# Expert layer with the combine weights multiplied onto the input of the first product

### What is the reference?

```python
gate_logits = x_flat @ Wg + bg + bias
topk_vals, topk_idx = jax.lax.top_k(gate_logits, TOP_K)      # TOP_K = 2
topk_w = jax.nn.softmax(topk_vals, axis=-1)
combine = (jax.nn.one_hot(topk_idx, NUM_EXPERTS) * topk_w[..., None]).sum(axis=1)
h = jax.nn.relu(jnp.einsum('td,edh->teh', x_flat, W1) + b1)
y = jnp.einsum('teh,ehd->ted', h, W2) + b2
out = jnp.einsum('ted,te->td', y, combine)
```

### What was edited?

The combine weights are spread for both halves by one product of 64 rows into one bank, and banks 4 and 5 alternate by step. VectorE multiplies them onto z (`zw`, four buffers), one operation for each step. The first product takes `zw`; ScalarE's Relu covers both halves in one operation and `down` reads its result `hb` directly. The biases of the first product become row 63 of `w1`: z's feature 63 is overwritten with 1, and row 63 of the weights is subtracted from the other rows, as the features sum to zero. The same is done to the gate's weights without a bias. TensorE now issues `up(k + 1)`, `spread(k + 3)`, `down(k)`. The side work moves to other steps, the preparation of constants moves behind the first eight transposes of the attention stage, and `products(NC - 1)` and `weights(LATE)` move from ahead of the first step to the fifth step of chunk 0. `turn_z(1)` and `normalized(1)` come ahead of the first step. ScalarE's roots for the last chunk move to the sixth step of chunk 0.

```diff
...
+        SIDE = [("z", 0), ("gate", 0), ("rows", 0), ("z", 1)]
+        for c in range(NC):
+            SIDE += [("gate", c + 1)] if c + 1 < NC else []
+            SIDE += [("turned", 0), ("shift", 0)] if c == 0 else [("y", c - 1)]
+            SIDE += [("rows", c + 1), ("turned", c + 1), ("shift", c + 1)] if c + 1 < NC else []
+            SIDE += [("z", c + 2)] if c + 2 < NC else []
+        SIDE += [("y", NC - 1)]
...
             for r in range(2):
-                sp.dma_start(w1[64 * r:64 * r + 64, :, :], A["ew1"].rearrange("e c h -> c e h")).then_inc(small, 16)
-                sp.dma_start(wg2[64 * r:64 * r + 64, r, :], A["wg"]).then_inc(small, 16)
-                sp.dma_start(sel32[32 * r:32 * r + 32, :], A["table"][0:32, T_SEL:T_END]).then_inc(small, 16)
+                rows = slice(64 * r, 64 * r + D - 1)
+                ew1 = A["ew1"].rearrange("e c h -> c e h")
+                sp.dma_start(w1[rows, :, :], ew1[0:D - 1]).then_inc(small, 16)
+                sp.dma_start(w1[64 * r + D - 1:64 * r + D, :, :], A["eb1"].rearrange("h e -> e h")[None, :, :],
+                             allow_slow_non_contiguous=True).then_inc(small, 16)
+                sp.dma_start(w1d[rows, :, :], ew1[D - 1:D].broadcast_to([D - 1, E, HID])).then_inc(small, 16)
+                sp.dma_start(wg2[rows, r, :], A["wg"][0:D - 1]).then_inc(small, 16)
+                sp.dma_start(wgd[rows, r, :], A["wg"][D - 1:D].broadcast_to([D - 1, E])).then_inc(small, 16)
+            sp.dma_start(sel32[:, :], A["table"][0:64, T_SEL:T_END]).then_inc(small, 16)
...
+            def prepared():
...
+                dve.wait_ge(small, 16 * N_SMALL)
+                then(v.tensor_tensor(bgb[:, 0, :], bgb[:, 0, :], bgb[:, 1, :], ALU.add))
+                v.tensor_tensor(w1[:, :, :], w1[:, :, :], w1d[:, :, :], ALU.subtract)
+                v.tensor_tensor(wg2[:, :, :], wg2[:, :, :], wgd[:, :, :], ALU.subtract)
+                for i in range(E):
+                    v.memset(order[:, i:i + 1], float(E - i))
+                v.tensor_copy(idh[:, :], idt[:, :])
+                v.tensor_copy(sel[:, :], sel32[:, :]).then_inc(sel_ok, 1)
...
+                then(v.tensor_tensor(zz[:, c % 2, :, :], zz[:, c % 2, :, :], part, ALU.add))
+                v.memset(zz[:, c % 2, :, D - 1:D], 1.0).then_inc(z_ok, 1)
...
             def weighted(k):
                 dve.wait_ge(wb_mm, k + 1)
-                dve.wait_ge(h_ok, k + 1)
-                if k >= 2:
-                    dve.wait_ge(y_mm, k - 1)
-                for r in range(2):
-                    last = v.tensor_tensor(hw[:, k % 2, r, :], ps[:, 4 + r, :], hb[:, k % 2, r, :], ALU.mult)
-                last.then_inc(hw_ok, 1)
+                if k >= 4:
+                    dve.wait_ge(h_mm, k - 3)
+                v.tensor_tensor(zw[:, k % 4, :], ps[:, 4 + k % 2, :], zt[:, k // E, :], ALU.mult).then_inc(zw_ok, 1)
...
-            products(NC - 1)
-            weights(LATE)
             ranked(0)
             combined(0)
+            normalized(1)
+            for k in range(3):
+                weighted(k)
             for c in range(NC):
                 for i in range(E):
-                    weighted(E * c + i)
+                    k = E * c + i
                     if i == 0 and c >= 1:
                         collected(c - 1)
-                    if i == 0 and c == 0:
-                        grown(0)
-                    if i == 1:
+                    if k + 3 < E * NC:
+                        weighted(k + 3)
+                    if i == 0 and c + 1 < NC:
+                        ranked(c + 1)
+                    if i == 2 and c + 1 < NC:
+                        combined(c + 1)
+                    if i == 3:
                         if c >= 1:
                             finished(c - 1)
                         else:
                             shifted(0)
-                        if c + 1 < NC:
-                            normalized(c + 1)
-                    if i == 3 and c + 1 < NC:
-                        ranked(c + 1)
-                    if i == 4 and c + 1 < NC:
-                        combined(c + 1)
-                    if i == 6 and c + 1 < NC:
-                        grown(c + 1)
+                    if i == 4 and c == 0:
+                        products(NC - 1)
+                        weights(LATE)
+                    if i == 5 and c + 2 < NC:
+                        normalized(c + 2)
+                    if i == 6:
+                        grown(c)
...
             def rows_of_weights(c):
@@ -1329,28 +1345,33 @@
             def hidden(k):
                 act.wait_ge(h_mm, k + 1)
                 if k >= 2:
-                    act.wait_ge(hw_ok, k - 1)
-                for r in range(2):
-                    last = nc.scalar.activation(hb[:, k % 2, r, :], ps[:, 2 * (k % 2) + r, :], ACT.Relu,
-                                                bias=b1[:, k % E:k % E + 1])
-                last.then_inc(h_ok, 1)
+                    act.wait_ge(y_mm, k - 1)
+                bank = 2 * (k % 2)
+                nc.scalar.activation(hb[:, k % 2, :, :], ps[:, bank:bank + 2, :], ACT.Relu).then_inc(h_ok, 1)
             ratio(0)
             rows_of_weights(0)
+            turned(1)
+            hidden(0)
             for c in range(NC):
                 for i in range(E):
-                    hidden(E * c + i)
-                    if i == 0 and c == 0:
+                    k = E * c + i
+                    if k + 1 < E * NC:
+                        hidden(k + 1)
+                    if i == 1 and c == 0:
                         turned_weights(0)
                     if c + 1 < NC:
-                        if i == 3:
-                            turned(c + 1)
+                        if i == 1:
+                            ratio(c + 1)
                         if i == 4:
-                            ratio(c + 1)
-                        if i == 6:
                             rows_of_weights(c + 1)
-                        if i == 7:
+                        if i == 5:
                             turned_weights(c + 1)
+                        if i == 5 and c == 0:
+                            for n in range(2):
+                                root(5 + n, slice(2 + n, 3 + n), LATE)
+                    if i == 7 and c + 2 < NC:
+                        turned(c + 2)
...
             def up(k):
+                pe.wait_ge(zw_ok, k + 1)
                 if k >= 2:
                     pe.wait_ge(h_ok, k - 1)
                 for r in range(2):
                     rows = slice(64 * r, 64 * r + 64)
-                    last = mm(ps[:, 2 * (k % 2) + r, :], w1[rows, k % E, :], zt[rows, k // E, :], start=True, stop=True)
+                    last = mm(ps[:, 2 * (k % 2) + r, :], w1[rows, k % E, :], zw[rows, k % 4, :], start=True, stop=True)
                 last.then_inc(h_mm, 1)
             def spread(k):
                 c, i = k // E, k % E
                 if i == 0:
-                    pe.wait_ge(side_free, side_z(c) + 3)
-                if k >= 1:
-                    pe.wait_ge(hw_ok, k)
-                for r in range(2):
-                    rows = slice(32 * r, 32 * r + 16)
-                    last = mm(ps[:, 4 + r, :], sel[rows, P * i:P * i + P], wth[rows, c % 2, :], start=True, stop=True)
-                last.then_inc(wb_mm, 1)
+                    pe.wait_ge(side_free, freed("rows", c))
+                if k >= 2:
+                    pe.wait_ge(zw_ok, k - 1)
+                mm(ps[:, 4 + k % 2, :], sel[:, P * i:P * i + P], wth[:, c % 2, :], start=True, stop=True).then_inc(wb_mm, 1)
             def down(k):
                 c, i = k // E, k % E
-                pe.wait_ge(hw_ok, k + 1)
+                pe.wait_ge(h_ok, k + 1)
                 if i == 0 and c >= 1:
                     pe.wait_ge(y_ok, c)
                 for r in range(2):
-                    last = mm(ps[64 * r:64 * r + 64, 6, :], w2[:, i, :], hw[:, k % 2, r, :], start=(i == 0), stop=(i == E - 1))
+                    last = mm(ps[64 * r:64 * r + 64, 6, :], w2[:, i, :], hb[:, k % 2, r, :], start=(i == 0), stop=(i == E - 1))
                 last.then_inc(y_mm, 1)
...
             turn_z(0)
             gate(0)
             turn_weights(0)
+            turn_z(1)
+            spread(0)
+            spread(1)
+            up(0)
+            spread(2)
             for c in range(NC):
                 for i in range(E):
                     k = E * c + i
-                    up(k)
-                    spread(k)
-                    if k >= 1:
-                        down(k - 1)
-                    if c == 0 and i == 0:
-                        shift(0)
-                    if c == 0 and i == 1:
-                        shift_out(0)
-                    if c >= 1 and i == 1:
+                    if k + 1 < E * NC:
+                        up(k + 1)
+                    if k + 3 < E * NC:
+                        spread(k + 3)
+                    down(k)
```

(87 more changed lines are left out.)

### What does the profiler show before the change?

One profiled execution on the slowest core, in us unless ns is written; L12 is line 12 of the kernel. 1 busy time (PEld: TensorE's weight loads), 2 busy tenths in 40 slices (PEclk: granted clock), 3 DMA queues, 4 the chain that ended last, 5 costly groups with the idle time before them and its releaser, 6 DMA issues. The chain is left out here.

```text
span 1612.6 us, 45299 instructions
## 1 busy us (share of the span) xinstructions
PE 1389.8 (86%) x20052; PEld 557.5 (35%) x20052; DVE 1014.3 (63%) x1225; ACT 642.9 (40%) x867; POOL 278.8 (17%) x395
## 2 busy tenths in 40 slices
PE   3959989898898998987777269999999999958887
PEld 1614334243342433423422044343433433323232
DVE  2448888888878888875669263425435252367775
ACT  0215444454454443533535043434344344423433
POOL 3615325053160431502300000000000000000000
PEclk9969999999999999987879579999999999969999
DMA  5543646456365563644430311010010100000000
GB/s 87 151 91 104 167 105 190 106 145 167 101 179 124 137 170 91 172 120 110 120 46 9 74 34 26 2 28 1 2 27 2 28 1 1 1 1 7 7 14 13
DMA packets 112729, 119.42 MB, mean 74 GB/s; under 512 B 67844, under 2 KB 96740, under 8 KB 111256
## 3 DMA queue, kind: packets, MB, share of 16 engines
q1 hardware_dynamic: 97176, 78.76, 20.2%
q0 software_dynamic: 15360, 37.77, 8.7%
HBM read 75.44 MB, written 35.80 MB: 69 GB/s over the span
## 5 line engine op out<-in xcount | busy, mean ns | idle before, releaser
L432 ACT ACTIVATE r<-ps 128x2048 f32<-128x2048 f32 x128 | 240.4, 1878 | 298.1 <-PE ps L754 293.7
L553 DVE STREAM_TRANSPOSE rt<-r 128x2048 f32<-128x2048 f32 x128 | 291.4, 2278 | 4.1 <-ACT r L432 2.6
L1301 ACT ACTIVATE e<-ps_tok 128x512 f32<-128x512 f32 x336 | 182.4, 595 | 278.4 <-PE ps_tok L1381 278.4
L1381 PE MATMUL ps_tok<-ft 64*128 64x512 f32 x672 | 190.3, 641 | 0.9 <-DVE ft L1065 0.9
L1397 PE MATMUL ps_tok<-e,f 128*64 128x512 f32 x672 | 181.0, 617 | 0.2 <-ACT e L1301 0.2
L1095 DVE STREAM_TRANSPOSE turned_e<-e 128x1024 f32<-128x1024 f32 x120 | 145.1, 1232 | 55.4 <-ACT e L1301 55.4
L568 DVE STREAM_TRANSPOSE field<-ps 128x1024 f32<-128x1024 f32 x128 | 157.9, 1234 | 26.2 <-PE ps L743 25.0
L754 PE MATMUL ps<-field,tab 24*64 24x512 f32 x2048 | 152.5, 650 | 24.1 <-ACT r L432 19.3
L743 PE MATMUL ps<-zt,tab 48*64 48x192 f32 x2048 | 119.5, 351 | 29.4 <-DVE field L568 14.5
L782 PE MATMUL ps<-rt,gsel 128*32 128x512 f32 x1024 | 137.1, 658 | 4.6 <-DVE qacc L562 3.2
L371 POOL TENSOR_SCALAR wch<-wch,tab 128x384 f32<-128x384 f32 x96 | 120.7, 1258 | 72.9 <-DMA wch<-in_fwt 52.1
(11 more groups left out here) (191 smaller groups left out, 1225.4 us busy)
## 6 DMA issues: line engine op xcount, KB each, us to landing
wch<-in_fwt POOLq DMA_DIRECT2D x96, 192.0 KB, 3.1
wch<-in_fwt POOLq DMA_DIRECT2D x192, 96.0 KB, 3.5
modes_scratch<-zo SPq DMA_DIRECT2D x96, 192.0 KB, 3.3
rs<-new_modes_scratch SPq DMA_DIRECT2D x72, 192.0 KB
new_modes_scratch<-rr SPq DMA_DIRECT2D x24, 432.0 KB
zt<-modes_scratch SPq DMA_DIRECT2D x16, 576.0 KB, 8.9
fi<-f SPq DMA_DIRECT2D x80, 64.0 KB, 2.0
zt<-modes_scratch SPq DMA_DIRECT2D x16, 288.0 KB
```

Of the source, the lines that this page charges most:

```text
L432: nc.scalar.activation(r[:, n % 2, :, :], ps[:, 0:4, :], ACT.Relu).then_inc(r_ok, 1)
L553: v.transpose(rt[:, n % 3, :, :], r[:, n % 2, :, :]).then_inc(rt_ok, 1)
L1301: nc.scalar.activation(e[:, n % 6, 512 * h:512 * h + 512], ps[:, (2 * n + h) % 3, :], ACT.Exp).then_inc(exp_ok, 1)
L1381: mm(ps[:, (2 * n + h) % 3, :], ft[rows, j * P:j * P + P], ft[rows, i0:i0 + 512], start=True, stop=True).then_inc(s_mm, 1)
```

### How long did it take before?

| what | value |
|---|---|
| median of three runs | 1619.62 us (1617.04 to 1621.36) |
| the profiled execution, its own time | 1614.46 us |
| its span, mean granted TensorE clock | 1612.6 us, 0.945 |
| busy TensorE / VectorE / ScalarE | 1389.8 / 1014.3 / 642.9 us |
| first product of an expert (L1478) starts | 1440.93 us |

### Did it help?

The kernel now needs 1.5% less time.

| what | before | after |
|---|---|---|
| median | 1618.91 us (1617.04 to 1621.36, 4 runs) | 1594.87 us (1587.66 to 1601.24, 4 runs) |
| ratio | | 0.9849, 95% interval 0.9803 to 0.9896 |
| span of the profiled execution, clock | 1612.6 us, 0.945 | 1585.4 us, 0.946 |
| from the first turning of z to the end | 186.7 us | 165.6 us |

A forecast was written before the change was run, and what follows sets the result against it. A 28.2 us chunk was taken as 24.2 us of TensorE's work and about 4 us of waits for VectorE's product. Terms 27 + 2 - 4 - 2 - 2 = 21 us less gave 1599 us, range 1590 to 1609.

The forecast's parts named there:

- The chunk came out as forecast: Full chunk of eight expert steps: expected near 23.6 us where it was 28.2, over six chunks 27 us less.
- TensorE's saving: Each full chunk: one spreading product in place of two was to save TensorE 0.8 us a chunk.
- Its step for the saving: Start of spreading to start of `down`: 0.32 us with two spreading products, estimated about 0.22 with one.
- All waits were put down to the weighted product: Full chunk: about 4 us of TensorE waits read as waiting for VectorE's product between the two matrix products.
- The lead it put: Expert steps: each step was to gain one to two steps of lead over VectorE.
- The start: Ahead of the first step: 2 us gained at the gate's result, first `down` about 4 us later behind the weights.
- Freeing VectorE for the gate's result: Ahead of the first step: VectorE picks up the gate's result late, working for the last chunk; moving that gives 2 us.
- The second z: Start: first `up` waits for z of chunk 1 to be made (2 us) and turned (2.9 at the low clock).
- the moved work of the last chunk: Chunk 0: 9 us of VectorE work and two ScalarE table loads land there and should cost 2 us.
- the low clock of the first steps: First expert steps: they run longer at the low clock, costing 2 us.
- The way to the other side: Side-work bursts reach TensorE through the shared bank; chunk stays 28 us, start adds 6 us: 1626 us; slower given 0.04.

### Why was the prediction right?

**The main cause.** A full chunk of eight expert steps fell from 28.20 to 23.65 us; chunks 1 to 3 alone, 24 steps, gave 13.64 of the 21.0 us. The trace shows 1.41 us of it as less busy time of TensorE and 3.14 us as waits of TensorE that ended (3.98 before, 0.84 after). Two things ended them. The larger is the new order: VectorE's weighted product is issued three steps ahead of its use and hangs on nothing of its step but the spreading, and the side work of TensorE stands elsewhere. With the weighted product done twice, so that VectorE was as busy as before (20.5 us a chunk), and four of its operations moved two steps earlier, TensorE waited only 1.82 and 2.01 us in the two chunks at the full clock, which took 24.63 and 24.82 us (a third, which began at the low clock, took 26.71 with a wait of 1.84). So about 2 of the 3.14 us ended by the order alone, with that move taken in. The smaller is VectorE's lesser work, the other 1 us or so; in the kernel before, with half of VectorE's product left out, the waits fell by 1.12 us and the chunk to 26.94. The order needs that lesser work, or those four operations moved: with the weighted product done twice and nothing else changed, TensorE waited 2.62 us for the side bank, its clock fell behind that, and a chunk took 27.07 us.

The lead itself was shown by taking one step of it away: 25.39 us with the same work on both engines, 1.68 us of them a new wait behind VectorE's ranking. The waits for ScalarE's copies out of the side bank (1.18 us) did not change when VectorE had less to do, and were gone in every kernel of the new order, with VectorE's work doubled too. What each respacing of a side product gives for itself was not run, nor what ScalarE's lesser work gives (9.72 us a chunk in place of 11.37).

**The chunk came out as forecast, by two errors that cancelled.** 23.6 us were forecast and 23.65 measured. The prediction put TensorE's saving at 0.8 us, which leaves 3.8 of its 4 us of waits to end; 1.41 and 3.14 were measured. Its step for the saving was wrong: it read 0.32 us from the start of the spreading to that of the second product, and expected 0.22 with one spreading product in place of two. It is 0.31 us, so the two products, each on its own 16 rows, had cost no more than one. The saving stands ahead of the spreading: from the start of the first product to that of the spreading went 1.06 us before and goes 0.96 now, 0.8 us in eight steps. That this is the forecast figure is luck. The Trainium skill, TensorEngine Tiling (Array Packing), section Key Properties, says that a change of the tiling mode drains the engine; before, products on 16 rows followed products on 64 rows, and now both are of 64 rows. The 0.10 us fit that, but no run isolated it. The other 0.6 us of TensorE's lesser busy time have no single place in the trace. Issuing the one spreading product twice cost 0.22 us each, 1.73 us of busy time a chunk, but on the same 64 rows, and so does not price the product that was removed.

**All waits were put down to the weighted product, and that was too simple.** The prediction read the 4 us of waits as TensorE's waiting for VectorE between the two matrix products. Only 1.29 us were that; 1.18 us were waits for ScalarE's copies of the side bank and 1.36 us for other work of VectorE. They ended too, so the sum held, but by the new places of the side work, which the prediction did not count. The lead it put at one to two steps. The kernel issues the spreading three steps ahead, and in time that is 4.2 us, a little under two steps of 2.3 us, in the chunk whose ranking it has to cover.

**The start was forecast at 2 us more and cost 0.33.** Freeing VectorE for the gate's result gave 2.26 us up to the weights' being ready (2 were forecast). From there to the first second product it took 8.73 us in place of 6.14: 2.6 us more, where 4 were forecast. The second z was made in 2.2 us and turned in 2.85, as forecast (2 and 2.9). But the way from the first product of the experts to the first second product fell from 5.45 to 2.34 us, which the prediction did not count far enough. The first product ran in 1.13 us, where it had taken 2.08, now that the turning of the second z stands ahead of it, and neither a turning for the bias shift nor VectorE's multiplication stands between the two any more.

**Chunk 0 was the term that was too small.** The prediction gave it 2 us for the moved work of the last chunk and 2 for the low clock of the first steps. It took 31.71 us, 8.1 more than the later chunks, and so 2.3 us more than before the change. For 8 us VectorE did nothing else, three steps of lead are shorter than that, TensorE waited 2.17 and 2.71 us, and its clock fell each time (0.75 and 0.61 granted in the stretches behind these waits). With that work put back ahead of the first step, chunk 0 took 24.15 us, at a granted clock of 1.00, and the start 2.09 us more. So the moved work cost 7.56 us in chunk 0 where 2 were forecast, and the 2 us for the low clock of the first steps did not come; the stretch from the first turning of z to the end became 160.2 us in place of 165.6. So this part of the change costs 5.5 us of what the rest gives.

**The sum was met by luck.** 21 us were forecast and 21.0 were measured from the first turning of z to the end. By the prediction's terms (27 us over six chunks, 4.5 each) the start would have lost 2 us, chunk 0 gained 0.5, chunks 1 to 3 gained 13.5 and the last two 9.0; measured were a loss of 0.33, a loss of 2.30, and gains of 13.64 and 10.04. The loss in chunk 0 was balanced by the cheaper start and by the last two chunks. The median of the whole kernel fell by 24 us, and the spans of the two profiled executions differ by 27.2. The 6.2 us ahead of the first turning of z lie in the operator stage, whose end scatters by up to 17 us with the same code, and are not put down to the change.

**The way to the other side did not come about, but half of it is real.** The prediction named as its strongest rival that VectorE's bursts would still reach TensorE through the bank that all side work shares, with a chunk staying at 28 us. They do reach it: 0.84 us a chunk as the kernel stands, 2.6 us and a fallen clock once VectorE's product is done twice.

### What carries over to other kernels?

Move an elementwise product off the chain between two matrix products where the algebra allows it, and give it a lead over the bursts of other work on its engine. Measure that lead in time, from the start of the operation that makes its input to the moment at which the consumer could take the result, and not in steps: issued three steps ahead it was 4.2 us and covered 3.3 us of ranking, issued two steps ahead it was 1.4 us and left a wait of 1.68, and the three steps did not cover 8 us. Work moved out of a start where an engine waits anyway costs again where it lands; there it cost 7.6 us and saved 2.1. Write down every wait of a chunk with what ended it before naming one cause: here six of eight were for side work, more than half of the time.

### What did the runs show of the hardware?

The clock fell after shorter waits than we had expected, and not each time. With the lead of two steps, a wait of TensorE of 1.67 us behind 7.1 us of unbroken work was followed by a slow product (1.85 us for one that takes 1.13) in one chunk, and waits of 1.67 and 1.68 us in three other chunks were not. Waits of 1.82, 1.84 and 1.95 us left the next product at its full speed; those of 2.00, 2.17, 2.62 and 2.71 us did not. Such a fall cost 1.64 us of longer products in the chunk, behind the wait of 1.67 us as behind those of 2.62, where the granted clock of the chunk was 0.94. The Trainium skill, TensorE: Matmul & The Clock Gate, Part 1, says that the lower of the two clocks, 1.2 GHz, is the default and that activity releases the full one of 2.4 GHz; the turning of z at 2.85 us behind 8 us without work, in a stretch whose granted clock was 0.50, and at 1.58 us in the steady chunks, where it was 1.00, agrees with it.

Two products of 16 rows each, on rows of their own, took TensorE no longer than one of 64 rows (0.32 and 0.31 us to the start of the next), while two on the same 64 rows took 0.52.

The first VectorE operation behind the same operator stage started at moments 17 us apart in eight executions (919.27 to 936.35 us). A change of 1.5% of this kernel is read better from the stage that it touches than from the whole.
